# First layer taken column by column, with the row sums of the upper tiles made by ScalarE

## The edit

The first layer goes by columns. A hand-written list names for each of the 96 tile loads how its row sums are taken and how it is multiplied, and the thirteen places in memory for its quarters. The tiles above the diagonal are first loaded in another layout (`an`, nodes on the partitions) to be summed: row 0's by VectorE with a reduction along the free axis ("v"), the others by ScalarE with an accumulating copy ("a"). The tiles on and under the diagonal ("t") are added by VectorE as before, in operations of 1024 columns where they were of 2048. Once the factors of a column are known, its eight products follow; those above the diagonal load their tile once more. Each product of a column is added to U by VectorE. In the finishing step, d is stored to DRAM and loaded to all partitions in place of a product with a diagonal matrix, and the three parts of the squares are made by ScalarE and TensorE in place of GpSimd. The product with W2 is made ahead of the second layer from x loaded again; before, it was made at the start and stored. The scores and the products of the second layer are as before.

```diff
-def first_layer():
-    loads, plan, held = [], [], None
-    for s in range(NS + 1):
-        how = NATIVE if s - 1 < HOLD else PARTS
-        again = [(k, s - 1, False, how) for k in range(s - 1 if how == NATIVE else s)]
-        lower = [(s, j, True, NATIVE) for j in range(s)]
-        upper = [(s, j, True, None) for j in range(s + 1, NS)] + ([(s, s, True, None)] if s >= HOLD else [])
-        last = [(s, s, True, NATIVE)] if s < HOLD else []
-        if s == NS:
-            stage = again
-        elif s == NS - 1:
-            stage = lower[:1] + spread_out(again[:-2] + upper, lower[1:]) + again[-2:]
-        else:
-            stage = lower[:1] + spread_out(upper, spread_out(again, lower[1:])) + last
-        first = len(loads)
-        loads += stage
-        order = [first + t for t, tile in enumerate(stage) if tile[3] and tile not in last]
-        if held is not None:
-            order.insert(1, held)
...
+TILES = """
+    01v-0123 02v-4567 03v-89ab 04v-c012 05v-3456 06v-789a 07v-bc01 00tn2345
+    12a-6789 13a-abc0 10tn1678 14a-92ab 20tn3c40 15a-5169 30tn728a 16a-b3c4
+    40tn5016 17a-9728 50tnba3c 11tn4501 60tn9672 70tn8ba3 23a-c967 21tn28cb
+    24a-96a7 31tn3450 25a-961a 41tn278c 26a-b936 01-n41a5 27a-027b 51tn893c
+    22tn641a 61tn0527 71tnb893 34a-c052 32tn7bc8 35a-0592 42tn3641 36a-05a9
+    02-n72bc 52tn8035 37a-6a94 62tn172b 33tnc86a 12-n0934 72tn5172 45a-b093
+    43tn45b1 46a-0973 03-n2c86 53tn09a7 13-n435b 47a-12c8 63tn0124 44t-3659
+    23-n3015 73tn2a4c 56a-3013 54tn5021 04-p3453 64tn0425 57a-1313 14-p0413
+    24-p2504 34-p1325 55t-0413 74tn2504 44-p1325 67a-0401 65tn4320 05-p5143
+    15-p2501 25-p4325 75tn0143 35-p2501 66t-2453 45-p0124 55-p5301 76tn2453
+    06-p0124 16-p5013 26-p2450 36-p1324 46-p5013 77t-2450 56-p1324 66-p5013
+    07-p2453 17-p2453 27-p2453 37-p2453 47-p2453 57-p2453 67-p2453 77-p2453
+""".split()
+LOADS = [(int(t[0]), int(t[1]), t[2], t[3]) for t in TILES]
+PLACES = [int(place, 16) for t in TILES for place in t[4:]]
+def products():
+    order, held = [], None
+    for n, (row, col, summed, how) in enumerate(LOADS):
+        if how != "-" and row == col and summed == "t":
+            held = n
+        elif how != "-":
+            if held is not None and LOADS[held][1] == col:
+                order.append(held)
+                held = None
+            order.append(n)
+    return order
+PRODUCTS = products()
+TAIL = len(PRODUCTS) - NS
...
+TOTALS = {0: 0, 1: 25, 2: 57, 3: 90, 4: 119, 5: 154, 6: 184, 7: 216}
+SUMS, SCALED = {0: 40, 1: 82, 2: 134, 3: 185, 4: 228, 5: 270, 6: 310, 7: 346}, \
+    {0: 40, 1: 83, 2: 135, 3: 186, 4: 228, 5: 271, 6: 311, 7: 347}
+LOWS, HIGHS = {4: 229, 5: 272, 6: 313, 7: 349}, {4: 232, 5: 275, 6: 314, 7: 350}
+ADDED = [
+    42, 48, 56, 64, 72, 78, 86, 93, 100, 108, 110, 124, 124, 130, 138, 145, 152, 164, 164, 172, 173, 178,
+    187, 193, 204, 205, 216, 216, 221, 229, 236, 240, 243, 247, 253, 258, 262, 266, 273, 282, 286, 290, 294,
+    298, 303, 307, 314, 318, 323, 326, 330, 334, 338, 342, 350, 354,
+]
+RAW_TAIL, HI1, LO1 = (2, 3, 4, 5), (6, 7, 8, 9), (10, 11, 12)
...
+            def store_d(lo, hi):
+                sp.wait_ge(d_ready, hi)
+                sp.dma_start(d_dram.rearrange("i (b p) -> p i b", p=P)[:, lo:hi, :],
+                             dn[:, lo * BS:hi * BS].rearrange("p (i b) -> p i b", b=BS),
+                             allow_slow_non_contiguous=True).then_inc(d_stored, 16)
+            def load_d(f):
+                if f < 3:
+                    if f < 2:
+                        column_done(sp, 4 + f)
+                    sp.wait_ge(d_stored, 16)
+                else:
+                    sp.wait_ge(z_step, (f - 3) * Z_OPS + 2)
+                    sp.wait_ge(d_stored, 32)
+                sp.dma_start(d_all[f % 3], d_dram[f:f + 1, :].partition_broadcast(P)).then_inc(d_in[f % 3], 16)
+            for n, (row, col, how, _) in enumerate(LOADS):
+                f = n - (len(LOADS) - NS)
+                if f == 1:
+                    store_d(0, 6)
+                    for t in range(3):
+                        load_d(t)
+                if f == 3:
+                    store_d(6, NS)
+                if f > 3:
+                    load_d(f - 1)
+                tile = an[above.index((row, col))] if how in "va" else at[row * NS + col]
+                for k in range(4):
+                    place = PLACES[4 * n + k]
+                    if raw_before[4 * n + k] is not None:
+                        consumed(sp, raw_before[4 * n + k])
+                    sp.dma_start(quarter[:, place, :, :], tile[:, 2 * k:2 * k + 2, :]).then_inc(raw_in[place], 16)
+            load_d(NS - 1)
...
+            sp.wait_ge(z_step, (NS - 1) * Z_OPS + 2)
+            sp.dma_start(x_again, xt).then_inc(x_back, 16)
...
+            def totals(g, k):
+                for i, q in TOTALS.items():
+                    if q == 4 * g + k:
+                        n = max(n for n in range(len(LOADS)) if LOADS[n][0] == i and LOADS[n][2] == "t")
+                        pe.wait_ge(summed, summed_after(n, 3, "t"))
+                        if i:
+                            pe.wait_ge(rn_ready, i)
+                        for b in range(BS):
+                            mm = pe.matmul(ps[:, SMALL, b:b + 1], sums[i][:, b * P:(b + 1) * P], ones[:, 0:1],
+                                           start=True, stop=True)
+                        mm.then_inc(rnat_done, 1)
...
+            pe.wait_ge(x_back, 16)
+            for j in range(NS):
+                pair = (2, 0, 4, 6, 0, 4, 6, 0)[j]
+                if j > 3:
+                    pe.wait_ge(q_ready, j - 2)
+                for b in range(BS):
+                    mm = pe.matmul(ps[:, pair + b // HB, (b % HB) * P:(b % HB + 1) * P],
+                                   x_again[:, (j * BS + b) * P:(j * BS + b + 1) * P], w12s[:, D:2 * D],
+                                   start=True, stop=True)
+                mm.then_inc(q_proj_done, 1)
...
+            def sum_rows(n, k):
+                row, col = LOADS[n][:2]
+                place = PLACES[4 * n + k]
+                landed(act, n, k)
+                if row > 1:
+                    act.wait_ge(rn_ready, row - 1)
+                for b in range(2):
+                    act.activation(quarter[:, place, b, :], quarter[:, place, b, :], ACT.Copy,
+                                   accum_out=nat[:, row % 2, 2 * k + b, col - row - 1:col - row]
+                                   ).then_inc(nat_summed, 1)
...
+            def keep_part(f, t):
+                if t:
+                    act.wait_ge(part_off, 2 * f + t)
+                else:
+                    act.wait_ge(sq_done, f + 1)
+                    act.wait_ge(rnat_done, NS)
+                p0 = (0, 64, 96)[t]
+                act.activation(sqp[p0:P, f * SB:(f + 1) * SB], ps[p0:P, 0:2, :].rearrange("p c i -> p (c i)"),
+                               ACT.Copy).then_inc(part_kept, 1)
...
+            def sum_quarter(n, k):
+                row, col, how = LOADS[n][:3]
+                place = PLACES[4 * n + k]
+                landed(dve, n, k)
+                if how == "v":
+                    dve.tensor_reduce(nat[:, row % 2, 2 * k:2 * k + 2, col - row - 1], quarter[:, place, :, :], AX.X,
+                                      ALU.add).then_inc(rows_summed, 1)
+                    return
+                if k == 0 and not any(t[0] == row and t[2] == "t" for t in LOADS[:n]):
+                    if row == NS - 1:
+                        dve.wait_ge(rnat_done, 1)
+                    dve.tensor_tensor(sums[row], quarter[:, place, 0, :], quarter[:, place, 1, :], ALU.add
+                                      ).then_inc(summed, 1)
+                    return
+                for b in range(2):
+                    dve.wait_ge(summed, summed_after(n, k, "t") - 2 + b)
+                    dve.tensor_tensor(sums[row], sums[row], quarter[:, place, b, :], ALU.add).then_inc(summed, 1)
+            def row_sums(i):
+                cols = slice(i * BS, (i + 1) * BS)
+                dve.wait_ge(rnat_done, i + 1)
+                if i == NS - 1:
+                    dve.tensor_copy(rn[:, cols], ps[:, SMALL, 0:BS]).then_inc(rn_ready, 1)
+                else:
+                    if i:
+                        n = max(n for n in range(len(LOADS)) if LOADS[n][0] == i and LOADS[n][2] == "a")
+                        dve.wait_ge(nat_summed, summed_after(n, 3, "a"))
+                    else:
+                        dve.wait_ge(rows_summed, 4 * (NS - 1))
+                    dve.tensor_reduce(nsum[:, :], nat[:, i % 2, :, 0:NS - 1 - i], AX.X, ALU.add
+                                      ).then_inc(nsum_ready, 1)
+                    dve.wait_ge(nsum_ready, i + 1)
+                    dve.tensor_tensor(rn[:, cols], ps[:, SMALL, 0:BS], nsum[:, :], ALU.add).then_inc(rn_ready, 1)
+            def scale_weights(i):
+                cols = slice(i * BS, (i + 1) * BS)
```

(178 more changed lines are left out.)

387 lines of the change are left out of this document (124 added, 263 removed).

## The computation

```python
def _lap_mul(A, x):
    d = 1.0 / jnp.sqrt(jnp.sum(A, axis=-1))
    return d[:, None] * (A @ (d[:, None] * x))
z = jax.nn.leaky_relu(_lap_mul(A, x) @ W1 + b1, negative_slope=0.1)     # first layer
sq = jnp.sum(z * z, axis=-1)                                            # scores
S = jnp.exp(-jnp.sqrt(jnp.maximum(sq[:, None] + sq[None, :] - 2.0 * (z @ z.T), 0.0) + 1e-10) / 2.0)
S = jnp.where(ranks < 4, S, 0.0)                                        # the four nearest of each node
out = _lap_mul(S + A, x) @ W2 + b2                                      # second layer
x = _layernorm(x + out)
```

## Baseline

| quantity | value |
|---|---|
| time, median of 3 (lowest to highest) | 3019.44 us (3016.61 to 3029.72) |
| profiled execution, its own time | 3024.08 us |
| span of its trace | 3022.3 us |
| mean granted clock of TensorE | 0.938 |
| busy: TensorE, VectorE, ScalarE, GpSimd | 2653.9, 2557.3, 1349.5, 1231.5 us |
| bytes moved | 756.31 MB, 250 GB/s over the span |

### Its profile

The page is one execution under the profiler, slowest core; times in us unless marked ns, Lnnn a source line. Parts: engine busy times, 40 slices in busy tenths (PEclk is TensorE's granted clock), DMA queues, the critical chain, the costliest instruction groups (busy, mean ns, idle before and its releaser), DMA issues.

```text
span 3022.3 us, 32798 instructions
## 1 busy us (share of the span) xinstructions
PE 2653.9 (88%) x10138; PEld 1762.5 (58%) x10218; DVE 2557.3 (85%) x2041; ACT 1349.5 (45%) x2533; POOL 1231.5 (41%) x801
## 2 busy tenths in 40 slices
PE   4526779999999898799999999999938999999997
PEld 3312334455555465466666666666627878778776
DVE  5686566687867788599999999999978999999998
ACT  3000000123233255344444444444446888888786
POOL 0000000000000127544444444444438888888886
PEclk8758889999999998899999999999969999999999
DMA  9798889998988866411111111111148999999996
GB/s 405 306 402 349 332 374 375 381 393 321 363 335 331 334 246 217 152 39 39 39 40 39 39 39 41 41 41 40 39 132 329 385 404 405 401 401 405 397 400 259
DMA packets 160168, 756.31 MB, mean 250 GB/s; under 512 B 20433, under 2 KB 61522, under 8 KB 77906
## 3 DMA queue, kind: packets, MB, share of 16 engines
q1 hardware_dynamic: 128978, 696.43, 58.5%
q0 software_dynamic: 20480, 50.36, 5.3%
q10 hardware_dynamic: 10624, 8.39, 0.8%
HBM read 738.33 MB, written 16.78 MB: 250 GB/s over the span
## 4 chain that ended last, share of the span: by engine, by line
PE 60%; DMA 14%; DVE 13%; issue 9%; ACT 2%; POOL 2%; SPq 0%; DVEq 0%; POOLq 0%; ACTq 0%
PE ps L574 24%; PE ps L442 13%; DMA ring<-at 12%; PE ps L485 9%; PE ps L576 7%; PE ps L462 5%; DVE quarter_part L1048 4%; DVE quarter_part L859 3%; PE ps L501 1%; DVE sums L838 1%; ACT quarter_part L755 1%; DVE U L1121 1%; POOL diag L1263 1%; POOL U L1263 1%; DMA diag<-q_dram,part 0%
## 5 line engine op out<-in xcount | busy, mean ns | idle before, releaser
L574 PE MATMUL ps<-z_hi,zst 128*128 128x512 f32 x2048 | 877.0, 487 | 9.7 <-DVEq L955 9.7
L485 PE MATMUL ps<-quarter_part,q_hi 128*128 128x512 f32 x2048 | 638.5, 393 | 78.7 <-DVE q_lo L1103 52.1
L838 DVE TENSOR_TENSOR sums<-sums,ring 128x2048 f32<-128x2048 f32 x224 | 506.2, 2289 | 159.5 <-DMA ring<-at 159.0
L1048 DVE TENSOR_TENSOR quarter_part<-ring,quarter_part 128x2048 fp32r<-128x2048 f32 x256 | 591.9, 2354 | 42.1 <-ACT quarter_part L755 28.5
L442 PE MATMUL ps<-ring,Y 128*128 128x512 f32 x1216 | 548.9, 612 | 49.7 <-DMA ring<-at 38.4
L755 ACT ACTIVATE quarter_part<-ring 128x2048 fp32r<-128x2048 f32 x256 | 489.2, 1919 | 138.5 <-DMA ring<-at 100.4
L729 ACT ACTIVATE ystage<-ps 128x512 f32<-128x512 f32 x512 | 305.2, 596 | 512.4 <-PE ps L576 455.0
L485 PEld LDWEIGHTS ps<-quarter_part,q_hi 128*128 128x128 f32 x2048 | 385.3, 189 | 166.7 <-issue 74.3
L442 PEld LDWEIGHTS ps<-ring,Y 128*128 128x128 f32 x1216 | 237.9, 197 | 347.7 <-issue 333.7
L574 PEld LDWEIGHTS ps<-z_hi,zst 128*128 128x128 f32 x2048 | 398.2, 194 | 55.8 <-DVEq L955 10.0
L1205 POOL TENSOR_TENSOR dn<-rn,mhalf 128x8 f32<-128x8 f32 x8 | 14.7, 1839 | 1010.0 <-ACT rn L602 1010.0
(11 more groups left out here) (122 smaller groups left out, 2749.1 us busy)
## 6 DMA issues: line engine op xcount, KB each, us to landing
ring<-at SPq DMA_DIRECT2D x640, 1024.0 KB, 8.9
U<-xt SPq DMA_DIRECT2D x2, 2048.0 KB, 9.6
xw_dram<-diag ACTq DMA_DIRECT2D x16, 256.0 KB, 7.1
z_dram<-part ACTq DMA_DIRECT2D x8, 512.0 KB, 4.8
Y<-xw_dram SPq DMA_DIRECT2D x1, 4096.0 KB, 15.1
ztmp<-z_dram SPq DMA_DIRECT2D x64, 64.0 KB, 1.8
q_dram<-Y SPq DMA_DIRECT2D x8, 512.0 KB, 5.9
U<-x SPq DMA_DIRECT2D x8, 512.0 KB, 10.5
```

Source lines behind the costliest of these rows:

```text
L485: mm = pe.matmul(ps[:, pair + c, :], w[:, j * BS + 2 * k + b, :], quarter_part[:, a, b, c * CH:(c + 1) * CH], start=(j + k + b == 0 and a ...
L574: pe.matmul(ps[:, pair + c, :], zst[:, q % 2, w, :], v[:, cols], start=(t == 0), stop=False)
L838: dve.tensor_tensor(sums[:, k % 2], sums[:, k % 2], quarter[:, slot, :, :], ALU.add).then_inc(summed, 1)
L1048: dve.tensor_tensor(quarter_part[:, LO2[v % len(LO2)], :, :], quarter[:, RAW2[v % len(RAW2)], :, :], quarter_part[:, HI2[v % len(HI2)], :, ...
```

## Forecast, written ahead of the run

Transfers were taken as the first layer's floor: 88 tiles by 935 us, finishing steps to 1055, last chain 1075, plus 35 for queues: 1110 us, 150 less; some 5 us given back makes about 2870 us, range 2820 to 2935.

## Timing with the edit

The edit saved 4.6% of the run time.

The changed kernel takes 2882.91 us (median of 4, 2880.18 to 2891.63) against 3024.58 us (median of 4, 3016.61 to 3032.85; the three runs of the table above and one more): ratio 0.9536, 95% interval 0.95 to 0.9573. The profiled execution of after took 2891.63 us (span 2889.8 us), that of before 3024.08 us (span 3022.3 us); the profiled execution of after is the longest of its four, so the spans differ by 132.5 us and the medians by 141.7 us.

What follows compares the result with a forecast made beforehand.

Steps and rivals of the forecast that it cites:

- the early idleness and the later pile: First layer by rows: TensorE 37 us busy in 100 early, clock 0.65, transfers at 332 GB/s; products piled up later.
- The floor of the transfers: First layer: 96 tiles, 403 MB, at 401 GB/s take 1004 us; from about 15 us, 88 tiles end near 935 us.
- The relief of VectorE: First layer's sums: 549 us before, 331 and about 64 us left, some 155 us less, against 28 more additions of 1.2 us.
- ScalarE's room for the 21 tiles: First layer: ScalarE, taken to be a third busy, has room for 21 tiles.
- The last eight products: First layer's tail: 21.0 us apart before; without GpSimd about 15 us per product on VectorE, 45 us less.
- The 35 us allowed in general for queues that wait for each other: First layer's end: 35 us added to the last chain's 1075 us, giving 1110 us.
- The second layer's start: Product with W2 ahead of the second layer gives back some 5 us on its path, partly hidden.
- The way to slower: Fixed VectorE and ScalarE queues starve TensorE; clock 0.65, native products 845 us, 296 us more, ending near 3160 us; slower 0.06.

## Afterwards

### Why the prediction was right

It gave 2870 us, 2820 to 2935, faster; measured were 2882.91 us.

**The main cause.** By rows, TensorE and the transfers took turns in the early rows: TensorE waited for a row's totals (59.6 us at row 1's), then worked off the tiles at hand (43 us) while loads waited for the places that these tiles held. So TensorE was busy for only 37 of the 102 us between row 0's totals and row 1's, the transfers fell behind, and the products left over filled TensorE from row 5 on (159 of the last 161 us before row 7's totals, with the transfers at 319 GB/s). By columns, each new column brings eight products as soon as its factors are known, and the transfers hardly pause: 410 GB/s up to row 7's totals, not 359, and those totals come at 906.5 us, not 1040.2. That gain of 133.7 us is the whole difference between the two spans, 132.5 us; the stretches behind give 1.2 us back. Halving the 38 native products shows that TensorE's work held the row order: it made the kernel before 84 us faster (3020.8 to 2937.1 us), and left the column order as it was (2885.6 against 2882.9 us). Two things stay open. With half of these products the row order still totals row 7 43 us behind the column order with half of them. And the new list gives out thirteen places by hand where twelve were reused in turn; no run shows what that alone is worth.

The prediction saw the early idleness and the later pile (37 us busy in 100, at 332 GB/s) and took it that by columns the transfers would run at their floor. That held. It did not say what had kept the transfers below it, the places that waiting tiles hold.

**The floor of the transfers** (96 tiles at 401 GB/s from about 15 us on, 88 of them by 935 us) was about right: the load of the first of the last eight tiles was issued before 930 us. The transfers ran at full rate from 5 us on, and at 410 GB/s on average up to row 7's totals.

**The relief of VectorE** was put beside the order as a second source, some 155 us of its work. The size was right: 397 us against 506 in the main groups, and with the small ones about 155 us less. Its weight was not: without the new order it brought nothing. With the upper sums all but left out of the kernel before, 226 us of VectorE's work, the time was the same (ratio 0.9995, 0.9973 to 1.0016). With the column order and all sums on VectorE the kernel took 2909.1 us, 110 us less than before; ScalarE's help brings the last 26 us or so. So the relief paid only where the order had made the transfers continuous. ScalarE's room for the 21 tiles was there (176 us of work), although it was not "a third busy": up to row 7's totals it was busy for 176 of 1025 us.

**The last eight products** were forecast at about 15 us apart and 45 us shorter together. They came 17.2 us apart, and the stretch from row 7's totals to the scores shrank by 3.3 us. This was the term that was mis-sized, in two ways. First, the 15 us counted VectorE alone: its four subtractions and five passes make 14.8 us (4 x 2.29 + 1.21 + 1.23 + 0.75 + 1.23 + 1.22), but the chain there has no VectorE in it; it runs through ScalarE's rounding, squares and parts and TensorE's products in turn, 17.2 us. And VectorE had been less slow before than the 4.2 us of the subtractions on the chain suggest: the mean of the 40 between 1040 and 1261 us was 2.78 us.

Second, the new way of d through DRAM and the early reload of x were not priced. The store of d, 6144 elements of 4 bytes, took 20.8 us to land, the queue that issues the loads waited for it, and TensorE was idle for 19.4 us; in runs of 32 bytes it took 5.0 us, the gap was 5.1 us, and the kernel took 2861.9 us. The store of the last z but one took 22.7 us behind 8 MB of loads, and ScalarE stood idle for 13.6 us until it had landed; with those loads issued later it took 3.2 us, and the scores began at 1113.1 us, not 1123.7.

That the total held is in part luck. The 35 us allowed in general for queues that wait for each other covered most of these two stores, which were not in the sum (with one or the other mended, the scores began 28.1 and 10.6 us earlier): the scores were forecast at 1110 us and began at 1123.7 us.

**The second layer's start** was given 5 us; from the scores' last search to the end after is 3.9 us longer in the profiled executions.

**The way to slower**, TensorE starved at a granted clock of 0.65 throughout, did not come: 0.89 from 100 to 200 us and 0.92 on average up to row 7's totals. The clock is not what the gain hangs on, since with half the native products the column order ran at 0.79 in the same time.

### What to carry to other kernels

Read the first layer by stretch and not by its mean. Where loads run below their full rate while an engine is idle early and full late (here 37 us busy of 102, then 159 of 161), look for a step in fixed order behind which tiles pile up in the buffers, and reorder the work so that products come as the tiles do. Here, relieving another engine showed nothing until that was done (ratio 0.9995). Before pricing a finishing step by its busiest engine, follow one round of its chain through all engines. Price every small transfer that a queue waits for: as single elements of 4 bytes a store of 24 KB took 20.8 us here and in runs of 32 bytes 5.0 us, and a store of 512 KB took 22.7 us behind 8 MB of loads and 3.2 us without them.

### What the runs showed that was not expected

The transfer engines were shown busy for about 9 us while they moved 1 GB/s: 6144 elements of 4 bytes, 24 KB, took 20.8 us to land, and 768 runs of 32 bytes 5.0 us.

The time did not follow TensorE's granted clock in column order: with half the native products the mean clock up to 906 us fell from 0.92 to 0.79, and row 7's totals still came 6 us earlier.
